# Encoder stage: residuals added by transposes, a copied exit, and a new order of the second norm's transposes and of the chunks that enter

## The edit

The residual products with the identity become transposes that the other products are added to. The second norm's transposes go ahead of the projections on TensorE, and the copy that reads them ahead of the queries on ScalarE. Entering chunks are transposed behind the attention's transposes. A leaving chunk is copied by ScalarE from bank 0 to SBUF, which frees the bank; VectorE takes its statistics in one slot and applies them in the next, in two fused operations per tile. The final bias is added to the stage's input in slots 48 to 63.

```diff
@@ -2248,8 +2248,8 @@
         T.wait_ge(k.sem("e2_h_bo"), u + 1)
         for t in range(QT):
             to = k.bank[3][:, S + t * P:S + (t + 1) * P]
-            T.matmul(to, attT[:, tile(t)], w["wo"], start=True, stop=False)
-            m = T.matmul(to, h_bo[:, tile(t)], k.ident[:, :], start=False, stop=True)
+            T.transpose(to, h_bo[:, tile(t)], k.ident[:, :])
+            m = T.matmul(to, attT[:, tile(t)], w["wo"], start=False, stop=True, skip_group_check=True)
         m.then_inc(k.sem("e2_out"), 1)
 
     def turn_xn1(u):
@@ -2279,7 +2279,7 @@
             T.wait_ge(k.sem("e2_gelu"), 2 * u + 2)
             if u:
                 T.wait_ge(k.sem("e2_xn2"), u)
-        T.matmul(to, h1_c2[:, tile(t)], k.ident[:, :], start=True, stop=False, skip_group_check=True)
+        T.transpose(to, h1_c2[:, tile(t)], k.ident[:, :])
         for n in range(NF):
             m = T.matmul(to, hidden[:, n * S + t * P:n * S + (t + 1) * P], w["w2"][:, tile(n)],
                          start=False, stop=(n == NF - 1), skip_group_check=True)
@@ -2300,7 +2300,7 @@
         hT = k.sb("e2_hT", [P, N])
         T.wait_ge(k.sem("e2_hT"), U2 - B + 2 * c + 2)
         if c:
-            T.wait_ge(k.sem("x_done"), s.x0 + c)
+            T.wait_ge(k.sem("e2_left"), c)
         T.wait_ge(k.sem("e2_exp_q"), min(LEAVE + 2 * c + 1, U2))
         for t in range(TPC):
             m = T.transpose(k.bank[0][:, tile(t)], hT[:, c * CH + t * P:c * CH + (t + 1) * P], k.ident[:, :])
@@ -2312,25 +2312,25 @@
     for g in range(LEAVE + 2 * NC):
         if 1 <= g <= U2:
             sum_states(g - 1)
+        if 4 <= g < U2 + 4:
+            turn_xn2(g - 4)
         if g < U2:
             if g > LEAVE:
-                T.wait_ge(k.sem("x_done"), s.x0 + (g - LEAVE + 1) // 2)
+                T.wait_ge(k.sem("e2_left"), (g - LEAVE + 1) // 2)
             project(g)
-        if g >= LEAVE and (g - LEAVE) % 2 == 0:
-            leave((g - LEAVE) // 2)
-        if g < 2 * NC and g % 2 and g // 2 + 1 < NC:
-            T.wait_ge(k.sem("e2_exp_q"), g + 1)
-            ln_turn(k, s, g // 2 + 1)
         if 1 <= g <= U2:
             attend(g - 1)
-        if 4 <= g < U2 + 4:
-            turn_xn2(g - 4)
         if 3 <= g < U2 + 3:
             narrow(g - 3, 0)
         if 2 <= g < U2 + 2:
             turn_xn1(g - 2)
         if 1 <= g <= U2:
             turn_att(g - 1)
+        if g < 2 * NC and g % 2 and g // 2 + 1 < NC:
+            T.wait_ge(k.sem("e2_exp_q"), g + 1)
+            ln_turn(k, s, g // 2 + 1)
+        if g >= LEAVE and (g - LEAVE) % 2 == 0:
+            leave((g - LEAVE) // 2)
         if 3 <= g < U2 + 3:
             narrow(g - 3, 1)
         if 1 <= g <= U2:
@@ -2444,26 +2444,38 @@
         V.tensor_scalar(k.sb(f"e2_h1_c2_{u % 2}", [P, S])[:, :], k.sb(f"e2_h1_{u % 2}", [P, S])[:, :],
                         layer_weights(k, u)["c2"], None, ALU.add).then_inc(k.sem("e2_h1_c2"), 1)
 
-    def leave(c):
-        xn, bank = k.sb("e2_left", [P, CH]), k.bank[0]
-        stats, mean_var, rstd = (k.sb(f"e2_left_{n}", [P, TPC * m]) for n, m in (("stats", 6), ("mean_var", 2), ("rstd", 1)))
-        V.wait_ge(k.sem("e2_left_turned"), c + 1)
+    def left(c):
+        return [k.sb(f"e2_left_{n}{c % 2}", [P, m]) for n, m in (("mean_var", TPC * 2), ("rstd", TPC), ("h", CH))]
+
+    def leave_stats(c):
+        stats, (mean_var, _, h) = k.sb("e2_left_stats", [P, TPC * 6]), left(c)
+        V.wait_ge(k.sem("e2_left"), c + 1)
         for t in range(TPC):
-            v.count(V.bn_stats(stats[:, t * 6:t * 6 + 6], bank[:, tile(t)]))
+            v.count(V.bn_stats(stats[:, t * 6:t * 6 + 6], h[:, tile(t)]))
         V.wait_ge(v.sem, v.n)
         for t in range(TPC):
             m = V.bn_aggr(mean_var[:, t * 2:t * 2 + 2], stats[:, t * 6:t * 6 + 6])
         m.then_inc(k.sem("e2_left_var"), 1)
+
+    def leave_apply(c):
+        mean_var, rstd, h = left(c)
         V.wait_ge(k.sem("e2_left_rstd"), c + 1)
+        scale, x = k.w["L2_final"][:, 0:D], k.chunk(c)
         for t in range(TPC):
-            v.count(V.tensor_scalar(xn[:, tile(t)], bank[:, tile(t)], mean_var[:, t * 2:t * 2 + 1], rstd[:, t:t + 1],
-                                    ALU.subtract, ALU.mult))
-        for at, op in ((0, ALU.mult), (1, ALU.add)):
-            V.wait_ge(v.sem, v.n)
-            v.count(V.tensor_tensor(tiles(xn[:, :]), tiles(xn[:, :]),
-                                    k.w["L2_final"][:, at * D:(at + 1) * D].unsqueeze(1).broadcast_to([P, TPC, D]), op))
-        V.wait_ge(v.sem, v.n)
-        V.tensor_tensor(k.chunk(c), xn[:, :], k.chunk(c), ALU.add).then_inc(k.sem("x_done"), 1)
+            v.count(V.scalar_tensor_tensor(out=h[:, tile(t)], in0=h[:, tile(t)], scalar=mean_var[:, t * 2:t * 2 + 1],
+                                           in1=scale, op0=ALU.subtract, op1=ALU.mult))
+        for t in range(TPC):
+            V.wait_ge(v.sem, v.n - (TPC - 1))
+            m = V.scalar_tensor_tensor(out=x[:, tile(t)], in0=h[:, tile(t)], scalar=rstd[:, t:t + 1], in1=x[:, tile(t)],
+                                       op0=ALU.mult, op1=ALU.add)
+            if t < TPC - 1:
+                v.count(m)
+        m.then_inc(k.sem("x_done"), 1)
+
+    def add_last_bias(c):
+
+        x = tiles(k.chunk(c))
+        v.count(V.tensor_tensor(x, x, k.w["L2_final"][:, D:2 * D].unsqueeze(1).broadcast_to([P, TPC, D]), ALU.add))
 
     prepare(0)
     for n in range(2):
@@ -2498,10 +2510,15 @@
             ln_apply(k, s, g // 2 + 1)
         if 1 <= g <= U2:
             norm_apply(k, "e2_xn1", g - 1, k.bank[3][:, HIGH])
+        if 3 * B <= g < 3 * B + 2 * NC and g % 2:
+            add_last_bias((g - 3 * B) // 2)
         if g < U2 and g % B == 10 and g // B + 1 < L2:
             prepare(g // B + 1)
-        if g >= LEAVE and (g - LEAVE) % 2 == 0:
-            leave((g - LEAVE) // 2)
+        if g >= LEAVE:
+            if (g - LEAVE) % 2 == 0:
+                leave_stats((g - LEAVE) // 2)
+            else:
+                leave_apply((g - LEAVE) // 2)
 
 
 def att2_scalar(k, s):
@@ -2559,20 +2576,27 @@
                 m = A.activation(hidden[:, n * S:(n + 1) * S], k.bank[5 + half][:, part], ACT.Gelu, bias=w["c1"][:, n:n + 1])
             m.then_inc(k.sem("e2_gelu"), 1)
 
+    def leave_copy(c):
+        A.wait_ge(k.sem("e2_left_turned"), c + 1)
+        if c >= 2:
+            A.wait_ge(k.sem("x_done"), s.x0 + c - 1)
+        A.copy(k.sb(f"e2_left_h{c % 2}", [P, CH])[:, :], k.bank[0][:, :]).then_inc(k.sem("e2_left"), 1)
+
     enter(0)
     for g in range(LEAVE + 2 * NC):
-        if g < U2:
-            exps_q(g)
-        if g < 2 * NC and g % 2 and g // 2 + 1 < NC:
-            enter(g // 2 + 1)
         if 4 <= g < U2 + 4:
             copy_h(g - 4)
         if g < U2:
+            exps_q(g)
             exps_k(g)
         if 2 <= g < U2 + 2:
             copy_h1(g - 2)
         if 1 <= g <= U2:
             copy_att(g - 1)
+        if g < 2 * NC and g % 2 and g // 2 + 1 < NC:
+            enter(g // 2 + 1)
+        if g >= LEAVE and (g - LEAVE) % 2 == 0:
+            leave_copy((g - LEAVE) // 2)
         if 2 <= g < U2 + 2:
             gelu(g - 2)
 
@@ -2582,7 +2606,7 @@
     G = k.nc.gpsimd
 
     def leave_rstd(c):
-        mean_var, rstd = k.sb("e2_left_mean_var", [P, TPC * 2]), k.sb("e2_left_rstd", [P, TPC])
+        mean_var, rstd = k.sb(f"e2_left_mean_var{c % 2}", [P, TPC * 2]), k.sb(f"e2_left_rstd{c % 2}", [P, TPC])
         G.wait_ge(k.sem("e2_left_var"), c + 1)
         k.g.count(G.tensor_scalar(rstd[:, :], tiles(mean_var[:, :], 2)[:, :, 1], LN_EPS, None, ALU.add))
         G.wait_ge(k.g.sem, k.g.n)
```

## The program it belongs to

```python
def layer(h, p):
    q = _phi((h @ wq + bq_).reshape(b, s, H, DH))
    k = _phi((h @ wk + bk_).reshape(b, s, H, DH))
    v = (h @ wv + bv_).reshape(b, s, H, DH)
    kv = jnp.einsum('bshd,bshm->bhdm', k, v)
    z = 1.0 / (jnp.einsum('bshd,bhd->bsh', q, k.sum(axis=1)) + 1e-06)
    att = jnp.einsum('bshd,bhdm,bsh->bshm', q, kv, z).reshape(b, s, d)
    h = h + att @ wo + bo_
    h = _ln(h, g1_, be1_)
    y = jax.nn.gelu(h @ w1 + c1_, approximate=False) @ w2 + c2_
    return (_ln(h + y, g2_, be2_), None)
h, _ = jax.lax.scan(layer, x, params)
return _ln(h, gf, bef)
...
x = x + _L2_attn_ref(_layernorm(x, axis=-1), ...)
```

## The kernel as it stood

| what | value |
|---|---|
| time, median of 3 (lowest, highest) | 3841.84 us (3837.32, 3850.02) |
| profiled execution: its time, its span | 3848.4 us, 3847.0 us |
| TensorE matmul busy | 3100.8 us, 81% |
| TensorE weight load busy | 2393.7 us, 62% |
| VectorE busy | 2393.2 us, 62% |
| ScalarE busy | 1766.7 us, 46% |
| GpSimd busy | 665.8 us, 17% |

### Profiler output for the unedited kernel

One profiled execution on the slowest core, in us unless ns is written; L12 is line 12 of the kernel. 1 busy time (PEld: TensorE's weight loads), 2 busy tenths in 40 slices (PEclk: granted clock), 3 DMA queues, 4 the chain that ended last, 5 costly groups with the idle time before them and its releaser, 6 DMA issues. The chain is left out here.

```text
span 3847.0 us, 78151 instructions
## 1 busy us (share of the span) xinstructions
PE 3100.8 (81%) x30506; PEld 2393.7 (62%) x30506; DVE 2393.2 (62%) x8668; ACT 1766.7 (46%) x3295; POOL 665.8 (17%) x1005
## 2 busy tenths in 40 slices
PE   4788887648595587889799999999976799858883
PEld 2366664336474464555688988989866455536673
DVE  5756647863486535555677777777765555574547
ACT  1133431124362243444588888888864444313320
POOL 0000001150553402110222222222221000010001
PEclk9789978779897698999899999999998899956765
DMA  5000000015100150000000000000000000000000
GB/s 164 1 2 3 3 2 1 6 35 140 56 20 16 51 151 18 12 12 1 1 11 1 11 11 2 10 11 11 1 1 1 1 1 1 1 0 3 3 3 22
DMA packets 77615, 76.96 MB, mean 20 GB/s; under 512 B 8249, under 2 KB 65986, under 8 KB 77122
## 3 DMA queue, kind: packets, MB, share of 16 engines
q1 hardware_dynamic: 69058, 55.17, 4.9%
q0 software_dynamic: 8192, 16.79, 1.5%
HBM read 45.07 MB, written 26.87 MB: 19 GB/s over the span
## 5 line engine op out<-in xcount | busy, mean ns | idle before, releaser
L136 POOL TENSOR_SCALAR rstd<-mean_var 128x4 f32<-128x4 f32 x96 | 27.8, 289 | 1916.2 <-DVE mean_var L127 1916.2
L2066 DVE SCALAR_TENSOR_TENSOR shared_floats<-bank,L_b,shared_floats 128x512 f32<-128x512 f32 x208 | 155.8, 749 | 258.2 <-ACT shared_floats L2141 258.2
L2141 ACT ACTIVATE shared_floats<-bank,L_b 128x512 f32<-128x512 f32 x208 | 142.9, 687 | 368.0 <-PE bank L1980 366.9
L2003 PEld LDWEIGHTS bank<-ffn,shared_floats 128*128 128x128 f32 x1664 | 218.0, 194 | 148.5 <-DVE shared_floats L2075 89.1
L1611 PE MATMUL bank<-shared_floats 32*128 32x32 f32 (+4 forms) x2048 | 230.5, 354 | 77.7 <-DVE shared_floats L1756 48.4
L165 PE MATMUL bank<-ident,xn 128*128 128x128 f32 x320 | 64.4, 336 | 270.3 <-DVE xn L153 202.1
L2284 PE MATMUL bank<-layer,shared_floats 128*128 128x128 f32 x2048 | 272.3, 277 | 0.0
L2559 ACT ACTIVATE shared_floats<-bank,layer 128x256 f32<-128x256 f32 x512 | 209.0, 470 | 111.4 <-PE bank L2271 111.4
L2003 PE MATMUL bank<-ffn,shared_floats 128*128 128x128 f32 x1664 | 224.9, 279 | 43.0 <-DVE shared_floats L2075 43.0
L1611 PEld LDWEIGHTS bank<-shared_floats 32*128 32x128 f32 x2048 | 179.8, 224 | 126.2 <-DVE shared_floats L1756 64.7
L1756 DVE TENSOR_REDUCE shared_floats<-bank 128x2 f32<-128x256 f32 (+3 forms) x320 | 134.8, 471 | 194.1 <-PE bank L1625 193.4
(11 more groups left out here) (298 smaller groups left out, 8560.3 us busy)
## 6 DMA issues: line engine op xcount, KB each, us to landing
shared_floats<-bins SPq DMA_DIRECT2D x32, 320.0 KB, 4.2
results<-shared_floats SPq DMA_DIRECT2D x32, 320.0 KB, 3.5
expert_weights<-in_dram_experts SPq DMA_DIRECT2D x32, 312.0 KB, 3.1
layer<-in_dram_layers SPq DMA_DIRECT2D x8, 902.0 KB, 5.5
bins<-zero SPq DMA_DIRECT2D x1, 5760.0 KB, 22.6
ffn<-in_ffn SPq DMA_DIRECT2D x1, 2496.0 KB
bins<-xn,f_bin_row POOLq DMA_INDIRECT x128, 2.2
results<-results,result_rows POOLq DMA_INDIRECT x128
```

The lines of the kernel that those rows point to most:

```text
L2003: m = T.matmul(k.bank[7][:, tile(t)], hid[:, tile(t)], down_w[:, tile(r)], start=False, stop=(r == ROWS2 - 1), skip_group_check=True)
L2066: V.scalar_tensor_tensor(out=act[:, :], in0=k.bank[3 + g % 2 * 2][:, :], scalar=b13[:, 2 * r + 1:2 * r + 2], in1=act[:, :], op0=ALU.add, o ...
L2141: A.activation(act[:, :], k.bank[2 + g % 2 * 2][:, :], ACT.Identity, bias=b13[:, 2 * r:2 * r + 1]).then_inc(k.sem("f2_identity"), 1)
```

## A guess before measuring

The prediction took TensorE, busy 704.53 of 710 us, to bound the steady encoder. It summed 46 (units) + 32 (exit) + 8 (entry) - 4 (bias additions) = 82 us saved, giving 3760 us, range 3715 to 3795.

## Measured

New time over old: 0.9743, so faster.

The changed kernel takes 3746.15 us (median of 8 runs, 3732.12 to 3759.02) against 3842.89 us (8 runs, 3837.32 to 3851.87): a ratio of 0.9743, 95% interval 0.9725 to 0.9761, 97 us less. The profiled execution took 3736.96 us, its span is 3735.6 us.

A forecast was written before the change was run, and what follows sets the result against it.

The forecast's parts named there:

- Four residuals of 0.11 us less each: Steady encoder units: four residual products become transposes, taking 0.44 us per unit off TensorE, which issues nearly without pause.
- The discount: Steady units: only 0.40 us counted of 0.63 saved, as the loop through statistics, state and attention isn't shortened; 46 us.
- Exit: Leaving chunks: ScalarE's copy removes TensorE's 7.14 us wait, some 3 us VectorE work stays; 32 us, bias additions cost 4.
- Entry: Encoder's first slots: chunks that enter behind the attention may save another 8 us.
- The way to the other side: Second norm's transposes, ahead of projections, wait for VectorE and ScalarE: 0.6 us more per unit, 3879 us; slower: 0.05.

## Review

### Why the prediction was right

3760 us were forecast, in a range of 3715 to 3795; 3746 us were measured, 97 us less than before where 82 were counted. The gain has two main causes. Some 43 us come from the steady units, 102 of them at 8.15 us before and 7.73 after: a loop through TensorE and ScalarE that had set their length was shortened by the transposes and opened by the new order. The eight early bias additions took 4 us of that back. Some 44 us come from the exit, where a leaving chunk no longer holds its bank through VectorE's whole normalisation: with the old exit put back alone, the bias additions with it, the kernel took 3786.0 us against 3746.2, which is those 44 us less the 4. The first slots, where chunks enter, gave the other 10 us of the encoder.

- **Four residuals of 0.11 us less each, 0.44 us of TensorE per unit.** Right in size: in the trace after, a residual is one record instead of two, and the next product follows 0.11 us later. But the step "TensorE is nearly without pause, so work taken off it counts" was too simple. With the transposes alone, in the kernel before, a unit took 7.815 us, 0.34 less; with the old residual products and everything else new, 7.93 us, 0.22 less; both together 7.73, 0.43 less and not 0.56. The unit before was closed in a loop: the first norm's transposes, the feed-forward products, the GELU, the queries' bias, a table load of 1.28 us, the exponential, the copy of the second norm, and again the first norm's transposes, which start 0.11 us after that copy. The transposes alone leave the loop closed and shorten it by three of their four savings, 0.33 us (8.15 - 0.33 = 7.82). The new order takes the queries' work out of it, and another limit then holds the unit, at 7.93 us with the old products and at 7.73 with the transposes.
- **The discount: 0.40 us counted of 0.63 per unit.** It came out close (0.43), and that is partly luck: no row gave the discount, and the two parts alone are worth 0.34 and 0.22 us, not 0.44 and 0.19. Its reason, that the path through VectorE's statistics and the attention stays as long, fits the trace after: the 0.19 us wait for the copy is gone, and TensorE now waits for VectorE's division before the attention's transposes (its weight loads stand idle for 0.26 us) and for VectorE's normalised tile before the second norm's transposes (about 0.08 us). That this path sets the 7.72 us is read from the waits and wasn't tried by a run.
- **Exit, 4 us for each of eight chunks, less 4 us for the bias: 28 us.** The mechanism was right, the size too small: with the old exit put back alone the kernel took 39.9 us more. The count took TensorE's wait of 7.14 us as the whole price of a chunk. In the trace before, the two slots of a leaving chunk, with one unit in each, took 17.2 + 10.1 us, 11.0 more than two steady units: besides that wait TensorE waited 1.58 us for the queries' exponential before the chunk's transposes, and the slot behind the long wait, at a mean granted clock of 0.77, took 2.0 us more than a steady one at 1.00. After the change the pair took 11.7 + 8.8 us, 5 more than two steady units; the VectorE work that stays in the loop, counted at 3 us, shows as a wait of 1.89 us there. That is 6.8 us less per chunk, and the last chunks, behind the last projection, gave another 7 us. The bias additions were sized right (3.9 us).
- **Entry, 8 us.** Right: with the old entry put back alone, units 2 to 14 took 8.4 us more, too little to show in the total (3747.9 us).
- **The way to the other side,** the second norm's transposes waiting each time ahead of the projections and costing 0.6 us per unit, was there in kind but not in size: in the trace after they wait about 0.08 us for VectorE in a steady unit, and the projection follows 0.06 us later than where nothing waits.

On the table load, the Trainium skill ("ScalarE: Activation LUTs", What ACT_TABLE_LOAD costs) states about 1283 ns, which the rows bear out (1.28 us), and a drain of about 1380 ns more for each switch. No row here shows that drain: in the kernel before the load runs from 2400.83 to 2402.11 us, and the exponential starts at 2402.12 us. The measurement decides.

### What to carry to other kernels

An engine that is 99% busy isn't proof that its work sets the pace: follow the short waits round (who releases the operation that waits, and what released that) until the chain closes, and see which operations lie on it. Two changes that act on the same loop didn't add up here (0.34 and 0.22 us alone, 0.43 together), so test each alone before adding their gains. At the end of a pipelined stage, look for a buffer that is held through a whole chain of steps; a copy of 0.6 us that frees it was worth as much here as 100 shorter units. And when a long wait goes, count what it leaves behind: here the slot after it ran 2.0 us longer at a lower clock.

### What the runs showed of the hardware

In the kernel before, TensorE waited 7.14 us behind a leaving chunk, and the next slot ran at a mean granted clock of 0.77 (rows under the old exit): it took 10.13 us instead of 8.15. In the exit after the change, TensorE waited 1.89 us for the state, and the products behind it then ran at the lower of its two clock levels (1.2 GHz) for a while: eight records of line 2284 took 1.92 us, the next eight 1.06 us. Slots of the same kind kept the full 2.4 GHz in other runs. Busy time by slot (columns as above, the eighth is the granted clock), after the change, then with the old entry (a first and a second leaving chunk), then with the residual products put back:

```profile
2773.58:2785.24 11.66, 9.77 (x58) 8.95 (x57) 8.06 (x31) 7.62 (x15) 1.87 (x5) 0.85 0.00 1
```

```profile
2778.04:2788.24 10.20, 8.31 (x58) 7.29 (x57) 8.05 (x31) 7.69 (x15) 1.87 (x5) 1.00 0.00 1
2797.07:2808.73 11.66, 9.78 (x59) 8.96 (x58) 8.05 (x31) 7.70 (x15) 1.88 (x5) 0.85 0.00 0
```

```profile
2798.12:2808.45 10.33, 8.53 (x63) 7.72 (x62) 8.06 (x31) 7.54 (x16) 1.88 (x4) 1.00 0.01 2
```

At a mean clock of 0.85 the slot is 1.3 to 1.5 us longer. With the residual products put back all four of these slots kept the full clock (10.32 to 10.33 us), after waits of 1.8 us, so units 116 to 127 took 101.30 us there against 105.59 after the change: more work on TensorE, and a shorter exit. Why waits of nearly the same length lowered the clock in some slots and not in others wasn't tried.
